# A graph layer on one core: message layer 1 of both groups of two pairs moved to the second edge phase, and TensorE's program unrolled

### What is the reference?

```python
feat = jnp.concatenate([x[dst], x[src], edge_attr], axis=1)      # 12500 x 768, x is 25000 x 256
h = silu(feat @ w_full1.T + b_full1) @ w_full2.T + b_full2
score = sigmoid(bn(h, gamma_int, beta_int))                      # bn: mean and variance over all edges
m = silu(feat @ w_n1.T + b_n1) @ w_n2.T + b_n2
out = segment_sum(score * m, dst, num_segments=25000)
y = relu(x + bn(out, gamma_bn, beta_bn))                         # bn over all nodes
return layernorm(x + y)
```

### Which lines change?

`LATE` is 10. Layer 1 of m is left to the second phase for the odd groups of pairs 0 to 9, as before, and for both groups of pairs 10 and 11 (groups 20 to 23). Pairs 10 and 11 are the fourth and fifth of the first phase. Their even group's features are sent to `x_turned` too, its g is neither computed there nor sent to `unit_dram`, and in the first phase their layer 1 of h is interleaved with the turns of the odd group. In the second phase layer 1 of m of groups 20 to 23 is done whole in the slots of groups 18 to 21. Both loops of TensorE over pairs (`in_order`, with a hardware loop over most of the pairs) become plain Python loops.

```diff
+    LATE = NP - 2
+    DEFER = [2 * r + 1 for r in range(LATE)] + list(range(2 * LATE, G))
+    SPILL = [g for g in DEFER if g != 1]
+    def halves_by_group(at):
+        plan = {}
+        for i in range(1, len(DEFER)):
+            for half in range(2):
+                plan.setdefault(at(i, half), []).append((i, half))
+        return plan
+    def chunks_by_group(at):
+        plan = halves_by_group(at)
+        return {g: [(i, half * HALF + k) for i, half in plan[g] for k in range(HALF)] for g in plan}
+    FEATURES = halves_by_group(lambda i, half: 2 * i - 5 + half if i <= LATE else LATE + i - 5 + half)
+    READY = chunks_by_group(lambda i, half: (2 * i - 3 if i <= LATE else DEFER[i] - 3) + half)
+    USED = chunks_by_group(lambda i, half: 2 * i - 2 + half if i < LATE else DEFER[i] - 2)
+    USED[0] = []
...
+        def later(p, odd):
+            return group(p, odd) in DEFER
+        def evens_now(p):
+            return sum(not later(q, 0) for q in range(p))
+        def sent(p, odd):
+            return sum(group(q, o) in SPILL for q in range(NP) for o in range(2) if (q, o) < (p, odd))
+        def parts_out(p):
+            return [HA, HB] if later(p, 0) else [HA, GA, HB]
...
 # SyncE, first phase
                     edge_rows(group(p + 1, 0), 1)
+                    if later(p, 0):
+                        send(p, 0)
...
-                    for q in range(3):
+                    for q in parts_out(p - 1):
...
 # ScalarE, first phase (VectorE's split_h and rest_chunk change places in the same way)
+                if later(p, 0):
+                    for k in range(KC):
+                        round_chunk(p, 1, k, p < NP - 1)
+                    silu_of_h(p, 0)
+                    take_h(p - 1, 1)
+                else:
+                    silu_of_h(p, 0)
+                    take_h(p - 1, 1)
+                    for k in range(KC):
+                        round_chunk(p, 1, k, p < NP - 1)
+                    silu_of_m(p)
                 take_h(p, 0)
                 if p < NP - 1:
                     for k in range(KC):
-                        round_chunk(p + 1, 0, k, 0)
+                        round_chunk(p + 1, 0, k, later(p + 1, 0))
...
 # ScalarE, second phase (VectorE alike)
+            for g in range(G):
+                high(g)
+                for i, k in READY.get(g, []):
+                    high_chunk(i, k)
+                if g + 2 in DEFER:
+                    silu_of_b(DEFER.index(g + 2))
+                if g + 2 <= G:
+                    score_of(g + 2)
+                take_sums(g)
...
 # TensorE, first phase
+            for p in range(NP):
+                final = p == NP - 1
+                def odd_rows(ks):
+                    for k in ks:
+                        last = l1_h(2 * p + 2, BACK, k, GE)
+                        if not final:
+                            last.then_inc(x_used, 1)
+                            turn_even(p + 1, k)
+                        elif k == KC - 1:
+                            last.then_inc(l1h_last, 1)
+                pe.wait_ge(silu_h, 4 * p if p else 2)
+                if later(p, 0):
+                    for k in range(KC):
+                        l1_h(2 * p + 1, FRONT, k, GE).then_inc(x_used, 1)
+                        turn_odd(p, k)
+                    l2_h(2 * p, GE if p else REST)
+                    pe.wait_ge(silu_h, 4 * p + 2 if p else 2)
+                    odd_rows(range(2))
+                    l2_h(2 * p + 1, GE)
+                    odd_rows(range(2, KC))
+                else:
...
-            in_order(pe, body, [(0, 1), (1, NP - 2), (NP - 1, 1)], 2)
...
 # TensorE, second phase
+            for g in range(G):
+                for i, k in USED.get(g, []):
+                    l1_b(i, k)
+                l2_m(g + 1)
+                combine(g, g % 2)
+                turn_message(g + 1)
...
-            in_order(pe, body2, [(0, 1), (1, NP - 2), (NP - 1, 1)], 2)
```

More of the change, by code:

```diff
@@ L61, in gnn_program @@
     HALF = KC // 2
+    LATE = NP - 2
[14 more added lines that the diff above has]
+    USED[0] = []
     table = nc.dram_tensor("node_table", (TR, F), F32, kind="Internal").ap()
-    x_dram = nc.dram_tensor("x_turned", (NP, 2, P, HALF * GE), F32, kind="Internal").ap()
+    x_dram = nc.dram_tensor("x_turned", (len(DEFER), 2, P, HALF * GE), F32, kind="Internal").ap()
     unit_dram = nc.dram_tensor("unit_dram", (OUT, 3, P, MC * GE), F32, kind="Internal").ap()
@@ L221, in group, with parts_stored @@
             return G if p < 0 else 2 * pair_at(p) + odd
+        def later(p, odd):
[6 more added lines that the diff above has]
+            return [HA, HB] if later(p, 0) else [HA, GA, HB]
+        def parts_stored(p):
+            return sum(len(parts_out(q)) for q in range(p))
         c_ident, c_ones, c_mask = sem("c_ident"), sem("c_ones"), sem("c_mask")
@@ L288, in zeros, with send @@
                              zero[:, :].unsqueeze(1).to_broadcast([P, ZR * MC, P])).then_inc(zeroed, 16)
+            def send(p, odd):
+                for half in range(2):
+                    sp.wait_ge(x32_ready, KC * sent(p, odd) + HALF * (half + 1))
+                    sp.dma_start(x_dram[DEFER.index(group(p, odd)), half],
+                                 x32[:, half * HALF:(half + 1) * HALF, :].rearrange("p k e -> p (k e)")).then_inc(spilled[half], 16)
             for b in range(2):
@@ L325, in edges_sp @@
                     sp.wait_ge(taken_h, 2 * at(p - 1, 1) + 2)
-                    sp.wait_ge(silu_m, 2 * p + 2)
-                    for q in range(3):
+                    sp.wait_ge(silu_m, 2 * evens_now(p) + 2)
+                    for q in parts_out(p - 1):
                         sp.dma_start(unit_dram[p - 1, q], units[:, home_first(p - 1), q, :, :]
@@ L330, in edges_sp @@
                 if p < NP - 1:
[L331 to L334, removed]
+                    send(p, 1)
                     sp.wait_ge(turned, KC * at(p, 1) + KC)
@@ L338, in edges_sp, with features @@
             zeros(G)
-            def features(r, half):
+            def features(i, half):
+                if i > 1:
+                    sp.wait_ge(xlo_ready, KC * (i - 2) + HALF * (half + 1))
                 sp.dma_start(x32[:, half * HALF:(half + 1) * HALF, :].rearrange("p k e -> p (k e)"),
-                             x_dram[r, half]).then_inc(x32_in[half], 16)
+                             x_dram[i, half]).then_inc(x32_in[half], 16)
             for half in range(2):
-                sp.wait_ge(spilled[half], 16 * (NP - 1))
+                sp.wait_ge(spilled[half], 16 * len(SPILL))
                 features(1, half)
@@ L350, in edges_sp @@
                 dst_row(g, g, dst_in)
-            sp.wait_ge(xlo_ready, HALF)
             features(2, 0)
-            sp.wait_ge(stored, 16 * 3 * OUT)
+            sp.wait_ge(stored, 16 * parts_stored(OUT))
             sp.wait_ge(zeroed, 16 * (G + 1))
@@ L361, in edges_sp @@
                     sp.wait_ge(added, 64 * g)
[L362 to L367, removed]
+                for i, half in FEATURES.get(g, []):
+                    features(i, half)
                 if g + TG <= G:
@@ L374, in edges_sp @@
                     sp.wait_ge(gmlo_ready, 2 * (2 * i) + 2)
-                    sp.dma_start(units[:, home(U + i), q, :, :].rearrange("p c e -> p (c e)"), unit_dram[i, q]).then_inc(unit_in[i], 16)
+                    if q in parts_out(i):
+                        sp.dma_start(units[:, home(U + i), q, :, :].rearrange("p c e -> p (c e)"), unit_dram[i, q]).then_inc(unit_in[i], 16)
                 if g == G - 2:
-                    sp.wait_ge(x_used, KC * (G + NP))
+                    sp.wait_ge(x_used, KC * (G + len(DEFER)))
                     early(sp)
@@ L451, in round_chunk @@
                 if out:
-                    if p > 0:
-                        act.wait_ge(spilled[k // HALF], 16 * p)
+                    if sent(p, odd) > 0:
+                        act.wait_ge(spilled[k // HALF], 16 * sent(p, odd))
                     act.activation(x32[:, k, :], bank[:, TURN + k % 2, :], ACT.Copy).then_inc(x32_ready, 1)
@@ L458, in silu_of_h @@
                 first = FRONT
-                if not odd or p < 0:
-                    act.wait_ge(l1h_front, p + 2)
+                if p < 0 or not odd and not later(p, 0):
+                    act.wait_ge(l1h_front, evens_now(p) + 2 if p >= 0 else 1)
+                elif not odd:
+                    act.wait_ge(x_used, KC * i + KC)
                 else:
@@ L477, in silu_of_m @@
                 if p >= U:
-                    act.wait_ge(stored, 16 * 3 * (p - U + 1))
+                    act.wait_ge(stored, 16 * parts_stored(p - U + 1))
                 act.wait_ge(x_used, KC * at(p, odd) + KC)
@@ L512, in edges_act, with high_chunk, silu_of_b @@
                     for k in range(KC):
-                        round_chunk(p + 1, 0, k, 0)
-            def high_chunk(r, k):
-                act.wait_ge(x32_in[k // HALF], 16 * r)
```

(100 more changed lines are left out.)

### What does the profiler show before the change?

The page is one execution under the profiler, slowest core; times in us unless marked ns, Lnnn a source line. Parts: engine busy times, 40 slices in busy tenths (PEclk is TensorE's granted clock), DMA queues, the critical chain, the costliest instruction groups (busy, mean ns, idle before and its releaser), DMA issues.

```text
span 992.5 us, 15207 instructions
## 1 busy us (share of the span) xinstructions
PE 900.6 (91%) x5066; PEld 752.1 (76%) x5066; DVE 622.2 (63%) x1650; ACT 579.9 (58%) x1291; POOL 409.2 (41%) x435
## 2 busy tenths in 40 slices
PE   4999999999999999999999999999724787999994
PEld 3888888888888888888788888888614665778772
DVE  3345554554554554555877777777504896899996
ACT  3354345435445435433867567665403994999997
POOL 4754353363453444400265665666661000224232
PEclk9999999999999999999999999999956999999997
DMA  6729986787586487471377887886457993999995
GB/s 193 223 63 311 364 267 218 247 273 237 174 259 196 151 245 224 148 243 43 86 175 178 204 207 179 201 191 137 63 81 256 417 375 108 325 363 361 348 348 219
DMA packets 126521, 220.89 MB, mean 223 GB/s; under 512 B 11686, under 2 KB 88968, under 8 KB 126464
## 3 DMA queue, kind: packets, MB, share of 16 engines
q1 hardware_dynamic: 97310, 156.22, 47.8%
q0 software_dynamic: 23488, 38.42, 18.1%
q10 hardware_dynamic: 5666, 25.60, 6.3%
HBM read 130.43 MB, written 89.78 MB: 222 GB/s over the span
## 4 chain that ended last, share of the span: by engine, by line
PE 55%; DMA 23%; POOL 13%; issue 5%; ACT 2%; DVE 2%; SPq 0%; POOLq 0%; ACTq 0%
PE bank L828 32%; POOL node_table L433 11%; DMA node_table<-sums,cur 10%; PE bank L836 7%; PE bank L812 6%; DMA rest<-in_x 6%; PE bank L1137 5%; DMA rest<-node_table 5%; PE bank L1147 2%; PE bank L1114 1%; POOL land L398 1%; PE bank L1139 1%; DMA first<-in_x 1%; DMA g<-in_src 1%; DMA land<-in_x,cur 0%
## 5 line engine op out<-in xcount | busy, mean ns | idle before, releaser
L398 POOL DMA_INDIRECT land<-in_x,cur x196 | 189.7, 968 | 58.9 <-issue 52.1
L433 POOL DMA_INDIRECT node_table<-sums,cur x98 | 160.2, 1635 | 102.1 <-DMA node_table<-sums,cur 60.4
L612 DVE TENSOR_TENSOR x_lo<-bank,x_hi 128x512 fp32r<-128x512 f32 (+1 forms) x150 | 101.8, 679 | 156.9 <-ACT x_hi L450 83.1
L450 ACT ACTIVATE x_hi<-bank 128x512 fp32r<-128x512 f32 (+1 forms) x150 | 88.3, 589 | 151.2 <-PE bank L812 151.2
L828 PE MATMUL bank<-x_hi,w1m_hi 128*128 128x512 f32 (+1 forms) x300 | 123.9, 413 | 0.0
L828 PE MATMUL bank<-x_hi,w1h_hi 128*128 128x512 f32 (+1 forms) x300 | 123.2, 411 | 0.7 <-DVE x_lo L612 0.7
L828 PE MATMUL bank<-x_lo,w1h_hi 128*128 128x512 f32 (+1 forms) x300 | 117.1, 390 | 0.0
L828 PE MATMUL bank<-x_hi,w1h_lo 128*128 128x512 f32 (+1 forms) x300 | 117.1, 390 | 0.0
L828 PE MATMUL bank<-x_hi,w1m_lo 128*128 128x512 f32 (+1 forms) x300 | 116.8, 389 | 0.0
L828 PE MATMUL bank<-x_lo,w1m_hi 128*128 128x512 f32 (+1 forms) x300 | 116.1, 387 | 0.0
L812 PE MATMUL bank<-ident,land 128*128 128x128 f32 x588 | 89.1, 274 | 3.4 <-DMA land<-in_x,cur 2.5
(11 more groups left out here) (183 smaller groups left out, 2059.5 us busy)
## 6 DMA issues: line engine op xcount, KB each, us to landing
node_table<-zero SPq DMA_DIRECT2D x25, 1024.0 KB, 11.7
rest<-node_table SPq DMA_DIRECT2D x34, 640.0 KB, 11.6
rest<-in_x SPq DMA_DIRECT2D x32, 640.0 KB, 7.1
out_rows<-rest ACTq DMA_DIRECT2D x32, 640.0 KB
x_turned<-x SPq DMA_DIRECT2D x22, 768.0 KB, 5.2
x<-x_turned SPq DMA_DIRECT2D x22, 768.0 KB, 4.3
land<-in_edge_attr SPq DMA_DIRECT2D x24, 512.0 KB, 4.9
drow<-in_dst SPq DMA_DIRECT2D x48, 256.0 KB, 4.6
```

The source lines that it names most:

```text
L398: pool.indirect_dma_start(out=land[0:r, slot, kind, t, :], out_offset=None, in_=x, in_offset=bass.IndirectOffsetOnAxis(ap=cur[0:r, slot, k ...
L433: pool.indirect_dma_start(out=table, out_offset=bass.IndirectOffsetOnAxis(ap=cur2[0:r, g % 2, t:t + 1], axis=0), in_=sums[0:r, g % 2, t, : ...
L450: act.activation(x_hl[0][:, k, 0:n], bank[:, TURN + k % 2, 0:n], ACT.Copy).then_inc(hi_ready, 1)
L612: dve.tensor_tensor(x_hl[1][:, k, 0:n], bank[:, TURN + k % 2, 0:n], x_hl[0][:, k, 0:n].bitcast(F32), ALU.subtract).then_inc(lo_ready, 1)
```

### How fast was the old version?

| what | before |
|---|---|
| time, median of 3 | 999.56 us |
| the profiled execution's own time | 994.24 us |
| its span | 992.5 us |
| TensorE busy | 900.6 us (91%) |
| GpSimd busy | 409.2 us (41%) |
| chain of waits: TensorE matmuls L828 / scatter on GpSimd L433 / its DMA | 32% / 11% / 10% |

### Did it help?

The kernel now needs 1.4% more time.

| | before | after |
|---|---|---|
| time, median | 999.53 us (998.91 to 999.62, 4 runs) | 1012.3 us (1010.6 to 1017.88, 4 runs) |
| ratio to before | | 1.0144, 95% interval 1.0116 to 1.0172 |
| profiled execution's own time / span | 994.24 / 992.5 us | 1010.83 / 1009.1 us |
| fourth and fifth pair of the first phase | 71.84 us | 75.87 us |
| first scatter of group 1 | 502.12 us | 504.56 us |

The kernel is 1.4% slower by the ratio, and its median is 12.8 us longer. The length of the two pairs is taken from SyncE's fetches of edge rows, which follow TensorE's turns (143.62 to 215.46 us before, 142.03 to 217.89 after). A turn is the transpose, by TensorE, of one chunk of a group's gathered features.

The account below looks back on a forecast made before the run. It took TensorE to bound the first edge phase and the scatter's indirect adds the second. From 999.6 us, 13 off in the first phase and 4.5 back in the second gave about 991 us, range 985.5 to 996.

Parts of the forecast that it names:

- 16.8 us come off the chain in the first phase: First edge phase, TensorE: one block of 36 layer-1 matmuls, 8.4 us, leaves each of two pairs, 16.8 us in all.
- 4 us of stalls for the second store of x32 and the full DMA engines: First phase, two changed pairs: ScalarE's next copy waits for x32's second store; estimated 4 us, so the phase ends 13 sooner.
- Full DMA engines: Two changed pairs: 768 KB of features stored twice more brings DMA near 341 GB/s, where the share reads 1.02.
- 4.5 us come back in the second phase: Second phase, slots of groups 18 to 21: 16.8 us of matmuls return, about 4 to 5 us left on the path.
- ScalarE's extra table loads: Second phase, groups 18 to 21: part of the losing case, delaying sums over 6 us; about 1001 us, slower 0.08.
- the full 12: Second phase: TensorE's lead over the scatter absorbs some 12 of the 16.8 us returned.
- The unrolling costs nothing: TensorE's two loops over pairs: unrolling put at nothing, since TensorE shows no gap in its loops.

### Why was the prediction wrong?

The prediction was 991 us (985.5 to 996), faster with a chance of 0.86; the kernel took 1012.3 us for 999.5 before, 12.8 us longer.

**The main cause.** The two pairs whose layer 1 of m was taken out of the first phase did not become 16.8 us shorter but 4.0 us longer (75.87 us for 71.84). Before, a pair began with a block of layer 1 of h and layer 2, and the turns (transposes) of the odd group's features came behind them, between the chunks of layer 1 of m. With layer 1 of m gone they moved between the chunks of layer 1 of h, to the very start of the pair: the first came 1.4 us after the start, where it had come 12.5 us after it. Two other engines had had that time: in the changed kernel ScalarE must wait for the store of x32, the one buffer from which features are stored, to land, and VectorE must work off its queue, before TensorE can go on. With buffers of their own for the additional features, the same bytes going out, the pairs took 68.6 us and the kernel 1004.1; with VectorE's order in the two pairs changed as well (low parts first, the counting of receivers between them, and SyncE's fetch of the receiver rows later) the pairs took 57.6 us and the kernel 993.6 us, 0.55% faster than the kernel before (0.29 to 0.82%). Those two repairs together give back 18.7 us.

Point by point:

- *16.8 us come off the chain in the first phase.* As a matter of matmul time it was right: with both hold-ups gone the pairs took 14.2 us less than before. In the changed kernel itself they took 4.0 us more.
- *4 us of stalls for the second store of x32 and the full DMA engines.* This is the step that failed. In the changed kernel the pairs are 20.8 us above the 55.0 us of matmul time (71.84 - 16.8). TensorE waited 14.8 us in them, and the other 6.0 us are turns and matmuls that took longer behind the waits, mostly at a lower clock (six matmuls in 2.36 us for 1.40). I named the store as a risk but priced it from the share of the DMA engines, and did not lay the time of the store beside the time at which ScalarE needs the buffer. That is right behind the first turn, which before came 12.5 us after the pair's start (8.40 of layer 1, 2.75 of layer 2 and six matmuls of 1.36 ahead of it); after, it comes 1.4 us after it (six matmuls), and a store issued at 142.46 us landed at 150.90. Part of this is SyncE's order: the first half of that store had been ready in the buffer since 137.60 us, and at the second stall since 154.61 us for an issue at 165.13. Issuing it when it is ready was not tried. VectorE's queue I did not see at all: 4.1 us of counting and 1.9 us of splitting g ahead of the first low part, a queue that was harmless while the first turn came so late.
- *Full DMA engines*, my reason for those stalls. Their share was 0.99 to 1.04 in the stretches in which most of the waits fell, but in the repaired kernel (own buffers and the new order) it was also 1.01 and 0.96 in stretches in which TensorE was 94 and 100% busy; over the two pairs it was 0.89 there and 0.77 in the changed kernel. With the zero writes moved away from the two pairs the stores landed in 6.1 to 6.9 us for 6.5 to 8.8, the pairs took about 72 us, and the kernel was not measurably faster (1011.2 us). The Trainium skill, "DMA: Bandwidth & Descriptors", section on queues, rings and completion order, says that each DMA engine takes a queue's descriptors in ring order; the trace agrees so far that a store issued behind 2 MB of zeros on the same queue took 8.4 us and without them 6.1; engines that are merely shared could show the same.
- *4.5 us come back in the second phase.* The mechanism was right and the size somewhat low: with 60 of the 72 added matmuls of groups 20 and 22 left out, the second phase was 6.75 us shorter in the changed kernel, whose time fell by 3.9 us, and 6.0 us in the repaired one, whose time fell by 5.5 us. The fetches and the work of ScalarE stayed in, and the second phase was then as long as in the kernel that was only unrolled (247.92 and 247.93 us), so ScalarE's extra table loads, which I had named as a way to lose, cost nothing that these traces show. Some 10 of the 16.8 us were absorbed, not the full 12: the second half of layer 1 of group 20 is used one slot earlier than the half whose place it takes, it is fetched only when a scatter has landed (at 667.16 us; the fetch began at 667.21 and took 4.35), and TensorE waited 2.5 us for it before the three long slots of 14.25 us began. How much of the lead that took was not tried alone.
- *The unrolling costs nothing.* Unrolled alone, the kernel before took 1001.8 us, 2.2 us more (ratio 1.0026, 1.0007 to 1.0045). The two pairs of the first phase are as long as before in its trace, 71.84 us. Where the 2.2 us go stays open: there is one trace of each, and single executions of the kernel before differed by more (995.4 to 1002.9 us).

The sum against the kernel that was only unrolled: 4.0 us in the two pairs and 6.7 in the second phase (254.67 against 247.93) are 10.7; the medians differ by 10.5 (1012.3 - 1001.8), and with the unrolling's 2.2 that is 12.7 of the 12.8 us measured. The node phase, 249.9 us in the trace after and 246.0 in the one before, was 252.5 us in the kernel that was only unrolled, so it says nothing of the moved work.

### What carries over to other kernels?

Work that is taken out of the bounding engine (the one that sets the time) is also the time in which the other engines finish theirs. Before it is taken out, list what stood finished at its end and ask of each whether it would be finished at its start: buffer stores by the time at which they are issued and their time to land, and the in-order queue of each engine by the work ahead of the item that is now needed first. An engine that is half idle on average can still be 6 us late at the one moment that counts; the cure was a second buffer and another order, with no work less.

### What did the runs show of the hardware that was not expected?

- A stall of TensorE costs more than its length: behind waits of 5.3 and 5.7 us the granted clock was 0.71 and 0.50 in a stretch of 5 us (0.50 is the lower of its two levels, 1.2 for 2.4 GHz, all through), and the first six matmuls took 2.36 and 2.56 us where they take 1.40 us at full clock. Behind a wait of 2.6 us it was 0.76 and six took 2.26; behind one of 1.3 us six took 1.41. In the two changed pairs four waits, 14.8 us in sum, went with a length 20.8 us above their matmul time. The Trainium skill, "TensorE: Matmul & The Clock Gate", Part 1, says that the throttled state is the default and that activity releases it; the trace agrees, with 0.50 behind the longest wait and 0.86 and 1.00 in the next two stretches.
- Replacing TensorE's hardware loops by straight code was not free: 2.2 us in 1000, while the instruction queue of the page went from 22 to 40 packets (0.36 to 0.66 MB). That the fetches are the cause was not shown.
